# A graph attention layer with its units in pairs on TensorE, fewer score rows gathered first, and its finish in two phases

### What is the reference?

```python
def _L2_gnn_ref(node_features, edge_index, W, a):
    src, tgt = (edge_index[0], edge_index[1])
    h = node_features @ W
    s_src = h @ a[:d_out]
    s_tgt = h @ a[d_out:]
    e = jax.nn.leaky_relu(s_src[src] + s_tgt[tgt], negative_slope=ALPHA)
    m = jax.ops.segment_max(e, tgt, num_segments=N)
    e_exp = jnp.exp(e - m[tgt])
    denom = jax.ops.segment_sum(e_exp, tgt, num_segments=N)
    attention = e_exp / denom[tgt]
    h_prime = jax.ops.segment_sum(h[src] * attention[:, None], tgt, num_segments=N)
    return jax.nn.elu(h_prime)
...
x = _layernorm(x + _L2_gnn_ref(x, edge_index, L2_gnn_W, L2_gnn_a), axis=-1)
```

### Which lines change?

TensorE takes the list of units two at a time: first both counts, then spreading or turning if one is due, then both additions. The half of PSUM rows that an addition uses goes by the unit's running number instead of by its group. At the begin, `FIRST_ROWS`, the number of spans whose scores are gathered before the loop, is 2 instead of 8 (8 indirect DMAs instead of 32); the other spans' scores are gathered in the loop, as those from the ninth on were. VectorE prepares the first two chunks of the counting grid before it waits for the tables of steps, and a small product for the features stands in the fourth chunk instead of ahead of all counts. In the finish the square roots of all chunks are taken by one instruction after all chunks are centred, and the scaling of all chunks follows it; the division's product is made by GpSimd for all chunks, the last scaling by GpSimd for chunks 1, 3 and 5, and by VectorE for 0, 2, 4 and 6.

```diff
@@ -2002,7 +2002,7 @@
 SOFT_SPANS = [(h, min(SPAN_HALVES, SB - h)) for h in range(0, SB, SPAN_HALVES)]
 CHUNKS_EACH = HI // UNITS
 SOFT_CHUNKS = len(SOFT_SPANS) * CHUNKS_EACH
-FIRST_ROWS = 8
+FIRST_ROWS = 2
 ROUND_UP = 0.05
 DVE_UNITS = (1, 3, 5)
 FINISH_LAG = 3
@@ -2098,7 +2098,8 @@
         into_in = [sem(f"into_in{c}") for c in range(NCH)]
         elu_in, clipped, elu_out = sem("elu_in"), sem("clipped"), sem("elu_out")
         centred, squares_made, squares_summed, root_done = sem("centred"), sem("squares_made"), sem("squares_summed"), sem("root")
-        x_ready, x_stored, steps_in = sem("x_ready"), sem("x_stored"), sem("steps_in")
+        x_ready, x_stored, steps_in = [sem(f"x_ready{q}") for q in range(2)], sem("x_stored"), sem("steps_in")
+        per_node_made, scales_made = sem("per_node_made"), sem("scales_made")
         block = ctx.enter_context(nc.Block())
 
         into = ring_f[:, 0:KN * W].rearrange("p (k w) -> p k w", k=KN)
@@ -2176,7 +2177,7 @@
                 sp.dma_start(row, S["step_of"][s:s + n].unsqueeze(0).to_broadcast([P, n])).then_inc(steps_in, 16)
             for c in range(NCH):
                 k, m = CHUNKS[c]
-                sp.wait_ge(x_ready, c + 1)
+                sp.wait_ge(x_ready[c % 2], c // 2 + 1)
                 sp.dma_start(node_view(nxt.gather_table)[:, k:k + m, :], X[:, k:k + m, :]).then_inc(x_stored, 16)
             sp.wait_ge(x_stored, 16 * NCH)
             sp.wait_ge(steps_in, 16 * len(step_parts(S)))
@@ -2230,6 +2231,16 @@
                 if (n - LAG - CE - 2) % CE == 0 and u == 3 and 0 <= j < J:
                     store(j)
 
+            for c in range(NCH):
+                s = span(c)
+                pool.wait_ge(per_node_made, c + 1)
+                nc.gpsimd.tensor_tensor(nodes[:, s, :], into[:, s, 0:D], spread(per_node[:, s], D), ALU.mult).then_inc(elu_in, 1)
+            pool.wait_ge(scales_made, 1)
+            for c in range(1, NCH, 2):
+                s = span(c)
+                nc.gpsimd.tensor_tensor(X[:, s, :], nodes[:, s, :], spread(stat[:, 1, s], D), ALU.mult
+                                        ).then_inc(x_ready[1], 1)
+
         @block.tensor
         def _(pe):
             ident = S["ident"]
@@ -2240,7 +2251,7 @@
                 if h == 0:
                     wait(pe, merged, j - 1)
                 pe.wait_ge(finished if unit.on_vector else heavy_made, unit.of_its_kind + 1)
-                side = D * (h % 2)
+                side = D * (n % 2)
                 pe.matmul(acc[j % 2][side:side + D, 0:width(j)], H[:, h, 0:D], heavy[:, n % W_SLOTS, 0:width(j)],
                           start=h < 2, stop=h >= KN - 2).then_inc(added, 1)
 
@@ -2276,27 +2287,32 @@
                                      start=True, stop=True)
                 last.then_inc(merged_turned, 1)
 
+            pe.wait_ge(squared, 1)
+            pe.matmul(top_ps[:, 0:1], S["ones"][0:D, :], squares[:, :], start=True, stop=True).then_inc(normed, 1)
             pe.wait_ge(tiles_in, 16 * 7)
             for a in range(2):
                 last = pe.matmul(turned_ps[:, a * P:a * P + SB], tiles[:, a * P:(a + 1) * P], ident[0:SB, 0:SB],
                                  start=True, stop=True)
             last.then_inc(tiles_turned, 1)
-            pe.wait_ge(squared, 1)
-            pe.matmul(top_ps[:, 0:1], S["ones"][0:D, :], squares[:, :], start=True, stop=True).then_inc(normed, 1)
-            pe.wait_ge(choice_made, 1)
-            pe.matmul(score_ps[:, 0:D], minus_last[:, :, :].rearrange("p a f -> p (a f)"), S["w3"][:, 0:D], start=True,
-                      stop=True).then_inc(features_made, 1)
-            for n, m, u in units(-1, TIMES):
-                if n + 1 < SOFT_CHUNKS:
-                    count(n + 1, u)
-                j = n // CE - 1
-                if n % CE == 1 and u == 0 and 0 <= j < J:
-                    spread_columns(j)
-                j = (n - LAG - CE - 1) // CE
-                if (n - LAG - CE - 1) % CE == 0 and u == 1 and 0 <= j < J:
-                    turn_merged(j)
-                if 0 <= m < SOFT_CHUNKS:
-                    add(m, u)
+            order = units(-1, TIMES)
+            for pair in zip(order[0::2], order[1::2]):
+                for n, m, u in pair:
+                    if n + 1 < SOFT_CHUNKS:
+                        count(n + 1, u)
+                for n, m, u in pair:
+                    if n == 3 and u == 0:
+                        pe.wait_ge(choice_made, 1)
+                        pe.matmul(score_ps[:, 0:D], minus_last[:, :, :].rearrange("p a f -> p (a f)"), S["w3"][:, 0:D],
+                                  start=True, stop=True).then_inc(features_made, 1)
+                    j = n // CE - 1
+                    if n % CE == 1 and u == 0 and 0 <= j < J:
+                        spread_columns(j)
+                    j = (n - LAG - CE - 1) // CE
+                    if (n - LAG - CE - 1) % CE == 0 and u == 1 and 0 <= j < J:
+                        turn_merged(j)
+                for n, m, u in pair:
+                    if 0 <= m < SOFT_CHUNKS:
+                        add(m, u)
 
         @block.scalar
         def _(act):
@@ -2340,11 +2356,10 @@
                     act.wait_ge(clipped, c + 1)
                     act.activation(neg[:, span(c), :], neg[:, span(c), :], ACT.Exp, scale=-1.0).then_inc(elu_out, 1)
                 if c > 0:
-                    act.wait_ge(squares_summed, c)
-                    act.activation(stat[:, 1, span(c - 1)], stat[:, 1, span(c - 1)], ACT.Sqrt).then_inc(root_done, 1)
-                if c < NCH:
-                    act.wait_ge(centred, c + 1)
-                    act.activation(X[:, span(c), :], nodes[:, span(c), :], ACT.Square).then_inc(squares_made, 1)
+                    act.wait_ge(centred, c)
+                    act.activation(X[:, span(c - 1), :], nodes[:, span(c - 1), :], ACT.Square).then_inc(squares_made, 1)
+            act.wait_ge(squares_summed, 1)
+            act.activation(stat[:, 1, :], stat[:, 1, :], ACT.Sqrt).then_inc(root_done, 1)
 
         @block.vector
         def _(dve):
@@ -2353,32 +2368,37 @@
 
             def prepare_nodes():
 
+                def mark(chunk):
+                    h = chunk * UNITS
+                    v.tensor_tensor(exceeds[:, h:h + UNITS, :], bc(place[:, h:h + UNITS], 2, [P, UNITS, P]),
+                                    bc(levels[:, :], 1, [P, UNITS, P]), ALU.is_gt).then_inc(grid_made, 1)
+
+                a = H[:, 0:KN, D]
+                v.tensor_tensor(squares[:, :], S["w3"][:, D:D + 1], S["w3"][:, D:D + 1], ALU.mult).then_inc(squared, 1)
+                v.tensor_scalar(levels[:, :], S["iota"][:, :], 1.0 / P, None, ALU.mult)
                 chain(v.tensor_copy(lane[:, :], S["lanes"][:, 0:1]))
-                v.tensor_tensor(squares[:, :], S["w3"][:, D:D + 1], S["w3"][:, D:D + 1], ALU.mult).then_inc(squared, 1)
                 chain(v.tensor_scalar(start_of[:, :], S["iota"][:, 0:SB], float(P), lane[:, 0:1], ALU.mult, ALU.add))
+                dve.wait_ge(rooted, 1)
+                chain(v.tensor_scalar(back[:, :], norm[:, :], 1e-30, 16.2, ALU.max, ALU.mult))
+                chain(v.reciprocal(scale[:, :], back[:, :]))
+                chain(v.tensor_scalar(place[:, :], a, scale[:, 0:1], 0.5, ALU.mult, ALU.add))
+                for chunk in range(2):
+                    mark(chunk)
+                dve.wait_ge(tiles_turned, 1)
+                chain(v.tensor_tensor(node_f[:, :], start_of[:, :], turned_ps[:, 0:SB], ALU.subtract))
+                v.tensor_copy(node[:, :], node_f[:, :]).then_inc(placed, 1)
                 dve.wait_ge(tiles_in, 16 * 7)
                 chain(v.tensor_tensor(gates[:, :], tiles[:, 0:P], before[:, :], ALU.subtract))
                 v.tensor_scalar(gates[:, :], gates[:, :], 1.0, BIG, ALU.subtract, ALU.mult).then_inc(gates_made, 1)
-                dve.wait_ge(tiles_turned, 1)
-                chain(v.tensor_tensor(node_f[:, :], start_of[:, :], turned_ps[:, 0:SB], ALU.subtract))
-                v.tensor_copy(node[:, :], node_f[:, :]).then_inc(placed, 1)
+                for chunk in range(2, CE):
+                    mark(chunk)
                 chain(v.tensor_copy(home_f[:, :], turned_ps[:, P:P + SB]))
                 chain(v.tensor_tensor(home_f[:, :], home_f[:, :], turned_ps[:, 0:SB], ALU.subtract))
                 v.scalar_tensor_tensor(out=home[:, :], in0=home_f[:, :], scalar=float(1 << 20), in1=node_f[:, :],
                                        op0=ALU.mult, op1=ALU.add).then_inc(homes_made, 1)
-
-                a = H[:, 0:KN, D]
                 v.tensor_scalar(steep[:, :], a, 1.0 - SLOPE, None, ALU.mult)
                 v.tensor_scalar(flat[:, :], a, -SLOPE, None, ALU.mult)
                 v.tensor_scalar(shallow[:, :], a, SLOPE, None, ALU.mult)
-                dve.wait_ge(rooted, 1)
-                chain(v.tensor_scalar(back[:, :], norm[:, :], 1e-30, 16.2, ALU.max, ALU.mult))
```

(41 more changed lines are left out.)

### Where does the old version spend its time?

One profiled execution on the slowest core, in us unless ns is written; L12 is line 12 of the kernel. 1 busy time (PEld: TensorE's weight loads), 2 busy tenths in 40 slices (PEclk: granted clock), 3 DMA queues, 4 the chain that ended last, 5 costly groups with the idle time before them and its releaser, 6 DMA issues. The chain is left out here.

```text
span 6089.4 us, 104762 instructions
## 1 busy us (share of the span) xinstructions
PE 4751.1 (78%) x33518; PEld 3394.9 (56%) x33518; DVE 3837.8 (63%) x7710; ACT 1956.7 (32%) x4461; POOL 3993.2 (66%) x4115
## 2 busy tenths in 40 slices
PE   5678787777777757877887887887549999999499
PEld 4566776676666646666666666665432222222199
DVE  4223766666665246777777777776547777777655
ACT  1112333333331122222222222221116666666611
POOL 4776777777777757777777777777724555555344
PEclk6565877777776555566556566555559999999799
DMA  6754766666666435555555555555322222232297
GB/s 169 166 155 128 216 179 184 177 180 182 179 178 168 129 80 140 158 152 149 151 150 148 148 151 153 155 150 134 90 80 84 95 90 90 90 92 75 72 367 296
DMA packets 897044, 902.75 MB, mean 148 GB/s; under 512 B 635823, under 2 KB 779479, under 8 KB 880372
## 3 DMA queue, kind: packets, MB, share of 16 engines
q1 hardware_dynamic: 568404, 708.29, 37.1%
q0 software_dynamic: 115488, 115.45, 9.3%
q10 hardware_dynamic: 212608, 72.31, 5.0%
HBM read 656.88 MB, written 239.54 MB: 147 GB/s over the span
## 5 line engine op out<-in xcount | busy, mean ns | idle before, releaser
L507 POOL DMA_INDIRECT gatv_G<-gatv_src,src_cols x1612 | 1527.7, 948 | 583.0 <-issue 450.0
L507 POOL DMA_INDIRECT mlp_G<-mlp_src,src_cols x1612 | 1531.2, 950 | 553.2 <-issue 487.6
L2244 PE MATMUL gsoft_acc<-keys,masks 128*64 128x512 f32 (+1 forms) x1568 | 838.7, 631 | 88.3 <-DVE keys L2409 57.6
L2198 POOL TENSOR_TENSOR keys<-src_lo,gsoft_ring 128x512 f32<-128x512 f32 (+1 forms) x448 | 503.6, 1129 | 501.9 <-PE gsoft_acc L2244 363.1
L553 DVE TENSOR_TENSOR mlp_zs<-mlp_z,mlp_G 128x448 f32<-128x448 f32 x231 | 143.9, 623 | 858.0 <-DMA mlp_G<-mlp_src,src_cols 655.5
L869 PE MATMUL mlp_z<-attr_w,mlp_attrT 128*128 128x256 f32 (+1 forms) x924 | 424.7, 555 | 317.8 <-DVE mlp_hot L526 240.7
L909 PE MATMUL gatv_sums<-gatv_msg,gatv_same 128*128 128x68 f32 x3234 | 635.2, 379 | 0.0
L909 PEld LDWEIGHTS gatv_sums<-gatv_msg,gatv_same 128*128 128x128 f32 x3234 | 630.3, 297 | 0.1
L869 PE MATMUL gatv_z<-attr_w,gatv_attrT 112*128 112x448 f32 x462 | 398.2, 963 | 274.4 <-DVE gatv_msg L597 267.4
L909 PE MATMUL mlp_sums<-mlp_zs,mlp_same 128*128 128x64 f32 x3234 | 546.4, 338 | 1.6 <-ACT mlp_out_rows L756 1.6
L2399 DVE SCALAR_TENSOR_TENSOR src_lo<-gsoft_above,gsoft_steep,work 128x512 f32<-128x512 f32 (+1 forms) x784 | 534.3, 725 | 5.6 <-DVE work L2442 2.4
(11 more groups left out here) (481 smaller groups left out, 8738.2 us busy)
## 6 DMA issues: line engine op xcount, KB each, us to landing
mean_block<-blocks SPq DMA_DIRECT2D x62, 1568.0 KB, 9.1
gsoft_ring<-blocks SPq DMA_DIRECT2D x105, 896.0 KB, 4.9
sums_gatv<-gatv_out_rows SPq DMA_DIRECT2D x231, 252.0 KB
mlp_rel<-rel_rows SPq DMA_DIRECT2D x116, 448.0 KB
gatv_rel<-rel_rows SPq DMA_DIRECT2D x116, 448.0 KB, 4.2
sums_mlp<-mlp_out_rows SPq DMA_DIRECT2D x231, 224.0 KB
blocks<-masks SPq DMA_DIRECT2D x31, 1568.0 KB
blocks<-work SPq DMA_DIRECT2D x31, 1568.0 KB
```

What stands on the lines that cost most here:

```text
L507: pool.indirect_dma_start(out=G[:, b.gq, j * L.gathered:(j + 1) * L.gathered], out_offset=None, in_=L.gather_table, in_offset=bass.Indirec ...
L2198: nc.gpsimd.tensor_tensor(by_half(heavy[:, n % W_SLOTS, 0:w], j), by_half(weight[:, k % E_SLOTS, 0:w], j), counts_of(m, u), ALU.mult).then ...
L2244: pe.matmul(acc[j % 2][side:side + D, 0:width(j)], H[:, h, 0:D], heavy[:, n % W_SLOTS, 0:width(j)], start=h < 2, stop=h >= KN - 2).then_in ...
```

### How fast was the old version?

| what | us |
| --- | --- |
| profiled execution, its own time | 6091.11 |
| its span | 6089.4 |
| first instruction of the third layer on VectorE | 4509.73 |
| first `lower` (a first limits chain stands before it) | 4568.48 |
| additions after a limits chain, in the 9th and the 15th span | 5161.37, 5610.44 |
| one count (128x512) on TensorE, the next start after it | 0.39, 0.32 |
| last merge of a span | 5714.64 |
| finish: `nodes` products (L2491) of two chunks | 5743.67, 5751.57 |
| activation table loads of ScalarE in the finish (L2341, L2344) | 11 of 1.283 |
| stretch 5100 to 5300: PE, DVE, ACT, POOL busy | 190.29, 142.23, 137.84, 112.75 |
| in it, mean granted clock of TensorE (1 is 2.4 GHz) | 0.97 |

### What did the forecast say?

TensorE bounds the third layer's loop until pairing frees it, then ScalarE; 200 us from full spans, 6 from the half-width end, 20 at the begin and 10 in the finish sum to 236 us. Forecast 5865 us, range 5820 to 5920.

### What happened to the run time?

Change in run time: -3.7%.

The changed kernel took 5878.75 us, the median of 8 runs (5857.94 to 5886.97); the kernel before took 6105.53 us in 8 runs (6087.95 to 6113.74). The ratio is 0.9629, 95% interval 0.9613 to 0.9645. The profiled execution took 5876.04 us, its span is 5874.3 us.

A forecast was written before the change was run, and what follows sets the result against it.

The forecast's parts named there:

- The sum: Whole kernel: 200 us from 14 full spans, 6 from the half-width end, 20 at the begin, 10 in the finish, 236.
- TensorE bounds the loop, and pairs free it: Third layer's loop: TensorE starts one unit every 1.32 us; with pairs 0.92 a unit, so it no longer bounds.
- The estimate of 1.85 us a pair, 0.92 a unit: TensorE in the loop: two partly overlapped counts of 0.39, paired additions, one change between forms, if both operands are ready.
- ScalarE then bounds, 1.06 us a unit; a span takes 60.5 us: Loop after pairing: ScalarE paces four units of 0.71 + 0.63 and three of 0.69 us in seven; span 14.3 us shorter.
- 48 x 1.07 + 1.9: First two terms of the predicted loop span of some 60.5 us: 48 units at 1.07 us, plus 1.9 left unnamed.
- 5.2 + 2: Last two terms of the predicted 60.5 us span, given beside a limits stall and slow clock said to stay.
- the three other terms: Old loop span of 74.8 us, beside 48 units: 2.9 us turning and spreading, 3.8 idle, some 3.2 of slow clock.
- The stall at the limits and the slow clock stay: Loop, once a span: VectorE's limits chain of about 5 us still stalls TensorE, and additions after it still run slow.
- 20 us at the begin, since counts fed by block transfers end last: Third layer's begin: with 8 gathers instead of 32, the 19.67 us wait for scores gives way to counts; 20 us less.
- 10 us in the finish: Finish: without table changes and waits, VectorE's 3.9 us paces a chunk instead of 7.9; products and stores bunch; 10 less.
- The way to the other side: Loop: additions don't overlap between full-width counts, pairs wait for operands from four slots; 1.45 us a unit, 6170 us; slower 0.03.

### Why was the prediction right, and where its terms were off?

**The main cause.** The kernel became 226.8 us faster (6105.53 to 5878.75), and 202.1 us of that come from taking the units in pairs on TensorE: with TensorE's list alone put back to one unit at a time the kernel took 6080.81 us. In the loop TensorE had been busy 94% of the time; a span of the loop went from 74.8 to 61.0 us. Taking pairs has two parts. With both additions of a pair on the same half of the array's columns, so that they cannot run at once, the kernel took 5976.32 us: 104.5 us come from grouping, which leaves fewer changes between full-width counts and half-width additions, and the other 97.6 us from two additions that run at the same time on opposite halves. The intervals between starts show both parts: two units took 2.65 us one by one, 2.40 in pairs on one half, and 1.55 on opposite halves. The Trainium skill's page TensorEngine Tiling (Array Packing), under Key Properties, says that a change of tiling mode drains TensorE and that different tiles work in parallel; the traces agree on the parallel work, with 0.85 us a pair for the overlap, and fit the drain, with 0.25 us saved where one pair of changes falls away; no run separates that drain from grouping as such.

**The sum.** The prediction added 206 us for the loop, 20 for the begin and 10 for the finish, 236 in all. Inside the traces it was 197.5 (14.8 + 179.3 + 3.4), 17.6 and 11.2, 226.2 in all.

**"TensorE bounds the loop, and pairs free it": right.** The step that carried it was a stretch of the old trace in which no counts stood between additions: there four passes took 1.36 us where two take 1.07. That showed the overlap before anything was changed. It understated it, as the second operand of that pair came late: with both ready, four passes take 1.08 us. The estimate of 1.85 us a pair, 0.92 a unit, should have been 1.55 and 0.77. It did no harm, since another limit came first.

**"ScalarE then bounds, 1.06 us a unit; a span takes 60.5 us": ScalarE right, the total right by luck.** A span took 61.0 us, but two errors cancelled. The first is ScalarE's pace. The prediction added up its listed durations, while successive ScalarE instructions overlap a little at their ends in the records (one starts 0.54 us after a start that lists 0.63), and seven units passed in 6.94 us: 0.99 a unit. Outside its waits ScalarE needed 50.0 us a span, where the prediction had 53.3 (48 x 1.07 + 1.9, if the 1.9 stands for its other work). The second is a stall that the prediction did not have. Once a span GpSimd issues four indirect DMAs in one go, for 4.9 us, and makes no products. The old TensorE, with 1.32 us a unit, idled 0.68 us at it; the fast one idled 4.48 us and then ran at the lower clock (a pair of additions took 1.97 us and not 1.08), and ScalarE waited too. With the four DMAs spread over four chunks, the same work, the kernel took 5825.2 us, 53.6 less (62.3 inside the traces), and a span 56.5. ScalarE's waits fell from 11.1 to 6.9 us a span, and what was left of them stood at the limits, where the prediction had 7.2 (5.2 + 2).

The overlap's 0.85 us a pair would be 21 us a span of 24.5 pairs; 6.9 came through. The burst took 4.5 of the rest. Behind that ScalarE stands: with the stores spread it worked 49.6 us of a span of 56.5 without a wait, as the prediction had it in kind. VectorE, busy 92% of that stretch, stands close behind. This is read from the traces; no run made ScalarE's work shorter.

The prediction's account of the old span was a little short: 48 units at 1.32 us and the three other terms give 73.3 us, not the 74.8 that they were to make up. A span has 49 units, and with 49 the terms give 74.6.

**"The stall at the limits and the slow clock stay": right.** TensorE idled 3.61 us there after and 3.84 before, and at both the next additions ran at the lower of the two clocks. The Trainium skill's page TensorE: Matmul & The Clock Gate, under HAM oscillation, describes a kernel whose matmuls fall back to the slow clock at each wait for data; here the waits are for other engines, and the mean granted clock of the loop was 0.96 before, 0.91 with two stalls a span and 0.96 again with the second one spread.

**"20 us at the begin, since counts fed by block transfers end last": nearly.** It was 17.6 us. The scores' wait of 19.67 us is gone, and the last wait is now for TensorE, whose counts wait for blocks. With 32 gathers first instead of 8, the layer up to its last merge took 1006.3 us and not 990.6: the first limits came 20.6 us later, and the spans gave some 5 of it back. The earlier counting grid and the other edits there gained nothing without the fewer gathers: the first limits then stood 57.0 us behind the layer's first instruction, against 54.1 in the kernel before.

**"10 us in the finish": right in size.** From the last merge to the end it was 11.2 us, 11.1 of it ahead of the fourth layer. A chunk was said to take VectorE 3.9 us once the waits for the square root's table were gone; it took 4.5, since VectorE's and GpSimd's instructions slow each other (below).

**The way to the other side** was that additions would not overlap between full-width counts and starve for operands from four slots. They overlap in full. Starving did happen, at the burst, and cost about a fifth of what the loop could have gained (53.6 of 202.1 + 53.6 us).

### What carries over to other kernels?

Look for the new order somewhere in the old trace: a tail in which the instructions between have run out can show what two half-width matmuls on opposite column halves do behind each other. Put half-width matmuls of opposite halves next to each other and the full-width ones together; each group then pays one change of form, and the halves overlap. When a bound engine is freed, search the engines that feed it for bursts longer than the slots between them hold (here four slots; by estimate, four units of 0.77 to 0.99 us, that is 3 to 4 us of work, against 4.9 us of DMA issues): a burst that cost 0.68 us can cost 4.5 and the fast clock with it, and one issue per chunk instead of four in a row takes it away.

### What did the runs show of the hardware that was not expected?

- Two f32 additions of 128 rows x 64 columns x 512 elements on opposite column halves took 1.08 us together, one alone 1.07. On the same half they took 1.93.
- In the finish GpSimd's product of 128x512 f32 took 1.04 us when VectorE did next to nothing and 1.38 beside VectorE instructions with two SBUF inputs. The second of these took 1.41 us instead of the 0.69 of before, while the first kept 0.65. The order differs: the first (L2515) had started 0.17 us ahead of GpSimd's product, the second started inside it:

```profile
5526.35 1.41 DVE L2518 SCALAR_TENSOR_TENSOR work<-gsoft_ring 128x512 f32<-128x512 f32 x1
...
5530.17 0.65 DVE L2515 SCALAR_TENSOR_TENSOR gsoft_ring<-work,X 128x512 f32<-128x512 f32 x1
5530.34 1.38 POOL L2237 TENSOR_TENSOR work<-gsoft_ring,gsoft_per_node 128x512 f32<-128x512 f32 x1 [3.12 <-DVE gsoft_per_node L2510]
5530.85 1.41 DVE L2518 SCALAR_TENSOR_TENSOR work<-gsoft_ring 128x512 f32<-128x512 f32 x1
```

  The Trainium skill's GPSIMD Engine Reference, under Specifications, says that GpSimd's SBUF interfaces are shared with VectorE, with contention where VectorE's instruction has two SBUF inputs. The trace agrees. In the loop, where one input of VectorE comes from PSUM, its instructions kept 0.68 to 0.75 us beside GpSimd's products.
- Splitting the last scaling of the finish between the two engines gained nothing. GpSimd's three products took 4.45 us and VectorE's four 4.57 beside them, up to 1.53 us each; in the kernel before, the same seven took VectorE 0.69 us each (0.23 for the last), by estimate 4.4 us in all.
- An indirect DMA's issue on GpSimd took 5.99 us instead of 0.94 beside five VectorE instructions that write the counting grid (5.08 us in all), which have two SBUF inputs too; it took 6.00 in the changed kernel. In the kernel before, beside seven such instructions, four issues took 0.95, 1.82, 1.70 and 1.70 us, so being beside them does not fix the price. Nor is it the first issue after a long idle time: before, that one took 0.94. Whether the same sharing is the cause was not tried.
